# Loading the first key head's weights together with x, slice by slice, in an attention and feed-forward kernel

**Trace summary.** The page is one execution under the profiler, slowest core; times in us unless marked ns, Lnnn a source line. Parts: engine busy times, 40 slices in busy tenths (PEclk is TensorE's granted clock), DMA queues, the critical chain, the costliest instruction groups (busy, mean ns, idle before and its releaser), DMA issues.

```text
span 274.1 us, 4319 instructions; the slowest of 8 cores (255.7 to 274.1 us)
## 1 busy us (share of the span) xinstructions
PE 255.8 (93%) x1539; PEld 232.0 (85%) x1539; DVE 200.6 (73%) x315; ACT 151.1 (55%) x327; POOL 80.7 (29%) x97
## 2 busy tenths in 40 slices
PE   5699989989999999899999999999999999999990
PEld 1599878988898798789998999888789999999980
DVE  2468989988989989988988847747655258576445
ACT  3366578368388478378557735456433256646211
POOL 0013446554264474354451414403300000000001
PEclk9689999999999999998888888888888888888887
DMA  6998524242345534543253410453121156786002
GB/s 144 290 302 233 176 78 116 79 144 88 115 153 155 153 119 154 154 155 115 77 192 117 140 55 0 153 150 99 42 77 48 32 172 146 277 211 166 0 0 77
DMA packets 12261, 35.30 MB, mean 129 GB/s; under 512 B 1488, under 2 KB 2128, under 8 KB 12240
## 3 DMA queue, kind: packets, MB, share of 16 engines
q1 hardware_dynamic: 12240, 35.03, 42.8%
HBM read 34.50 MB, written 0.52 MB: 128 GB/s over the span
## 4 chain that ended last, share of the span: by engine, by line
PE 67%; DVE 15%; ACT 8%; issue 6%; DMA 3%; SPq 1%; ACTq 0%; DVEq 0%
PE ps_out L373 7%; PE ps_out L374 7%; PE ps_out L375 7%; PE ps_proj L373 6%; PE ps_proj L374 6%; PE ps_proj L375 6%; PE ps_proj L426 6%; PE ps_scores L439 4%; ACT probs L678 3%; DMA x_raw<-x_cols 3%; ACT w_hi L643 2%; DVE w_lo L838 2%; PE ps_o L374 2%; PE ps_o L373 2%; PE ps_o L375 2%
## 5 line engine op out<-in xcount | busy, mean ns | idle before, releaser
L838 DVE TENSOR_TENSOR w_lo<-w_raw,w_hi 128x1024 fp32r<-128x1024 f32 (+2 forms) x67 | 78.1, 1174 | 13.1 <-ACT w_hi L643 13.1
L643 ACT ACTIVATE w_hi<-w_raw 128x1024 fp32r<-128x1024 f32 (+2 forms) x74 | 65.6, 914 | 3.2 <-DMA w_raw<-weights 2.7
L799 POOL TENSOR_TENSOR swapped<-swapped,cos_sin 128x512 f32<-128x512 f32 (+1 forms) x24 | 29.2, 1216 | 72.4 <-ACT swapped L664 72.4
L678 ACT ACTIVATE probs<-ps_scores,exp_bias 128x128 f32<-128x128 f32 x64 | 22.7, 366 | 39.1 <-DVE exp_bias L920 39.1
L373 PE MATMUL ps_proj<-x_hi,w_hi 128*128 128x256 f32 (+1 forms) x128 | 39.9, 312 | 0.8 <-DVE by_cos L874 0.4
L809 POOL TENSOR_SCALAR_AFFINE_SELECT masked<-pt_hi 128x512 fp32r<-128x512 f32 x32 | 28.9, 927 | 36.9 <-ACT pt_hi L685 36.9
L374 PE MATMUL ps_proj<-x_lo,w_hi 128*128 128x256 f32 (+1 forms) x128 | 38.1, 298 | 0.0
L375 PE MATMUL ps_proj<-x_hi,w_lo 128*128 128x256 f32 (+1 forms) x128 | 38.1, 298 | 0.0
L373 PE MATMUL ps_out<-w_hi,o_hi 128*128 128x512 f32 x64 | 27.5, 430 | 0.0
L374 PE MATMUL ps_out<-w_lo,o_hi 128*128 128x512 f32 x64 | 27.0, 421 | 0.0
L375 PE MATMUL ps_out<-w_hi,o_lo 128*128 128x512 f32 x64 | 27.0, 421 | 0.0
(11 more groups left out here) (139 smaller groups left out, 620.3 us busy)
## 6 DMA issues: line engine op xcount, KB each, us to landing
w_raw<-weights SPq DMA_DIRECT2D x47, 512.0 KB, 4.1
w_raw<-weights SPq DMA_DIRECT2D x16, 256.0 KB, 3.6
w_raw<-weights SPq DMA_DIRECT2D x11, 320.0 KB, 5.0
x_raw<-x_cols SPq DMA_DIRECT2D x4, 192.0 KB, 5.2
rows<-x_rows SPq DMA_DIRECT2D x1, 512.0 KB, 12.4
out<-rows SPq DMA_DIRECT2D x2, 256.0 KB, 2.3
cos_sin<-rope SPq DMA_DIRECT2D x1, 384.0 KB, 8.6
outside_sb<-outside SPq DMA_DIRECT2D x1, 256.0 KB, 12.3
```

The costliest lines, as they stand in the source:

```text
L643: act.activation(w_hi[:, split_slot(chunk), 0:wide], w_raw[:, raw_slot(chunk), 0:wide], ACT.Copy).then_inc(w_hi_done, 1)
L678: e = act.activation(place, merged_row, ACT.Exp, bias=exp_bias[:, s:s + 1], scale=SCALE, accum_out=sums[:, s:s + 1])
L799: pool.tensor_tensor(part, part, table, ALU.mult).then_inc(by_sin_done, 1)
L838: dve.tensor_tensor(out_, full, hi, ALU.subtract).then_inc(done, 1)
```

**Timings so far.**

| what | value |
|---|---|
| time, median of 3 runs | 259.27 us (258.91 to 259.83) |
| profiled execution, slowest core (core 4) | span 274.1 us |
| cores 0, 1, 6, 7 in that execution | span 258.1, 255.7, 257.2, 256.3 us |
| PE, DVE, ACT, POOL busy (core 4) | 93%, 73%, 55%, 29% |
| chain that ended last (core 4) | PE 67%, DVE 15%, ACT 8%, issue 6%, DMA 3% |
| DMA share of core 0, 8 to 10 and 10 to 13 us | 0.96 and 1.01 |
| granted TensorE clock of core 0, 5 to 8, 10 to 13 and 16 to 22 us | 1.00, 0.50, 1.00 |
| matmuls of cores 0, 1, 6, 7 from 13 to 16 us | 19, 27, 21, 28 |

**Reference program.**

```python
q, k, v = x @ wq, x @ wk, x @ wv                    # 32, 8, 8 heads of 128
q, k = rope(q, pos), rope(k, pos)
scores = q . k * 128 ** -0.5                        # allowed: j <= i and j > i - 128
x = layernorm(x + softmax(scores) @ v @ wo)
h1, h3 = x @ w1.T + 2 * (x @ a1.T) @ b1.T, x @ w3.T + 2 * (x @ a3.T) @ b3.T
g = silu(h1) * h3
x = layernorm(x + g @ w2.T + 2 * (g @ a2.T) @ b2.T)
```

**Modification.** The key head's weights for dimension slice k are appended to slice k of x in DRAM, so each of four transfers brings 512 columns (256 KB) and the key head has no chunk of its own. One split of a slice makes the parts of both. The key head's products are issued slice by slice, with 4, 3 and 3 warm-up matmuls after the first high product of slices 0, 1 and 2. The raw tile of x moves to memory that later holds the attention output.

```diff
+LEAD_WARM_UPS = (4, 3, 3)
+LED = SEEN + HEAD
-        return [("k", 0), ("v", 0)] + [("q", n) for n in range(LEAD)] + [("k", 1)]
+        return [("v", 0)] + [("q", n) for n in range(LEAD)] + [("k", 1)]
-SPLIT_LIMITS = {-1: 8, 0: 2, 1: 2, 2: 2, UNITS - 1: 1}
+SPLIT_LIMITS = {-1: 7, 0: 2, 1: 2, 2: 2, UNITS - 1: 1}
@@ SyncE
-            sp.dma_start(x_raw[:, 0, :], x_cols[:, 0, :]).then_inc(x_loaded[0], 16)
+            for k in range(KD):
+                sp.dma_start(x_raw[:, k, :], x_cols[k, :, :]).then_inc(x_loaded[k], 16)
             load_w(0)
-            for k in range(1, KD):
-                sp.dma_start(x_raw[:, k, :], x_cols[:, k, :]).then_inc(x_loaded[k], 16)
-            load_w(1)
             sp.dma_start(cos_sin[:, :, :], rope).then_inc(rope_loaded, 16)
-            load_w(2)
-            load_w(3)
-            load_w(4)
+            for c in range(1, RAW_SLOTS):
+                load_w(c)
@@ TensorE
+            def warm_up(times):
+                for _ in range(times):
+                    pe.matmul(ps_scores[:, 0:BANK], ones[:, 0:P], ones[:, :], start=True, stop=True)
+            def project_first():
+                ps = ps_proj[0][:, 0:SEEN]
+                def with_lo(k):
+                    pe.wait_ge(x_split, k + 1)
+                    w_hi_k, w_lo_k = x(k, slice(SEEN, LED))
+                    pe.matmul(ps, w_hi_k, x_lo[:, k, 0:SEEN], start=False, stop=False)
+                    return pe.matmul(ps, w_lo_k, x_hi[:, k, 0:SEEN], start=False, stop=k == KD - 1)
+                for k in range(KD):
+                    pe.wait_ge(x_hi_done, k + 1)
+                    pe.matmul(ps, x_hi[:, k, SEEN:LED], x_hi[:, k, 0:SEEN], start=k == 0, stop=False)
+                    if k < KD - 1:
+                        warm_up(LEAD_WARM_UPS[k])
+                    if k:
+                        with_lo(k - 1)
+                with_lo(KD - 1).then_inc(fill_done, 1)
-            for _ in range(WARM_UPS):
-                pe.matmul(ps_scores[:, 0:BANK], ones[:, 0:P], ones[:, :], start=True, stop=True)
-            for fill in fills_of(-1):
+            warm_up(WARM_UPS)
+            project_first()
+            for fill in fills_of(-1)[1:]:
                 project(fill)
@@ ScalarE and VectorE, the same in both
-            split_x(0)
+            for k in range(KD):
+                split_x(k)
             split_w(SPLITS[-1][0])
-            for k in range(1, KD):
-                split_x(k)
-            split_w(SPLITS[-1][1])
@@ host
+        lead = np.concatenate([seen.reshape(SEEN, KD, P).transpose(1, 2, 0), wk[:, 0:HEAD].reshape(KD, P, HEAD)], axis=2)
-                  "x_cols": seen.reshape(SEEN, KD, P).transpose(2, 1, 0),
+                  "x_cols": lead,
```

More of the change, by code:

```diff
@@ L205, in attention_and_ffn @@
         masked = sb(ctx, "masked", [P, 4, BANK], f32r)
+        raw_ctx = ExitStack()
+        x_raw = sb(raw_ctx, "x_raw", [P, KD, LED])
+        raw_ctx.close()
         o_hi = sb(ctx, "o_hi", [P, 2, BLOCKS, BANK], f32r)
@@ L223, in attention_and_ffn @@
         start = nc.sbuf_bytes_remaining
-        x_raw = sb(x_ctx, "x_raw", [P, KD, SEEN])
-        x_hi = sb(x_ctx, "x_hi", [P, KD, SEEN], f32r)
-        x_lo = sb(x_ctx, "x_lo", [P, KD, SEEN], f32r)
+        x_hi = sb(x_ctx, "x_hi", [P, KD, LED], f32r)
+        x_lo = sb(x_ctx, "x_lo", [P, KD, LED], f32r)
         x_bytes = start - nc.sbuf_bytes_remaining
@@ L315, in splits_after @@
         def splits_after(n):
-            return SPLITS[-1][2 + sum(AFTER_FILL[:n]):2 + sum(AFTER_FILL[:n + 1])]
+            return SPLITS[-1][1 + sum(AFTER_FILL[:n]):1 + sum(AFTER_FILL[:n + 1])]
         def drains_of(u):
@@ L423, in project @@
                         for k, (a, b) in enumerate(operands):
-                            if f == 0 and n < 2:
-                                pe.wait_ge((x_hi_done, x_split)[n], k + 1)
                             mm = pe.matmul(ps[:, cols], a[a_part], b[b_part], start=(n, k) == (0, 0), stop=(n, k) == (2, KD - 1))
```

**Effect.** Run time stayed within half a per cent, down by 0.41%.

| | before | after |
|---|---|---|
| time, median of 12 runs | 259.36 us | 258.31 us |
| ratio, 95% interval | | 0.9959 (0.9945 to 0.9972) |
| profiled execution, its own time / span | not recorded / 274.1 us | 261.76 / 260.0 us |
| start of the values' products, mean of 8 cores | 12.54 us | 10.72 us |
| start of the first scores, mean of 8 cores | 26.75 us | 25.42 us |

The last four rows are read from the timelines of the profiled executions, one of each kernel; on which chip that of the kernel before ran is not on record.

A forecast was written before the change was run, and what follows sets the result against it. The first 16 us were taken as bound by arrival of x and first weights, then by TensorE at low clock. 1.0 + 0.8 + up to 0.4 us, about 2.0, from 259.27 gave 257.2 us; range 256.1 to 259.0.

The forecast's parts named there:

- The last slice comes a few tenths sooner.: Transfers of x: one fewer, but the same 1 MB ahead of the value chunk; last slice at most a few tenths sooner.
- The key head ends near 11.3 us, the values start at 11.9, a gain of 1.0 us plus up to 0.4 for the transfers.: Prologue: three to five key-head products behind the last slice instead of nine or more; key head ends 11.3 instead of 12.9.
- The gaps are filled, and the clock stays up.: Gaps between slices of x: warm-up matmuls fill them, so TensorE's clock should be up by the last slice.
- At the high clock the values' products save 1.1 us, less 0.3: a second gain of 0.8 us.: Values' first twelve products: up to 0.42 us saved per group of four, 1.1 in all, less 0.3 for low weights.
- A lead of the prologue lasts to the end.: After the prologue: a lead seems to last; core 1 ended 2.4 us sooner than core 0, and TensorE is 93% busy.
- The starting point.: Kernel before: the forecast subtracts from 259.27 us, using a prologue where the values start only at 12.89 us.
- The way to slower.: Gaps between slices: clock still falls, ten warm-ups take twice as long and delay the key head; 259.9 us, slower 0.07.

**Why half of the gain came.**

The change made the kernel 1.05 us faster (259.36 to 258.31 us), and 257.2 us had been forecast. The main cause of the gain is that fewer of the first key head's products stand behind the last slice of x, and at the high clock, so that the value products start sooner: at 10.72 instead of 12.54 us on the mean of eight cores of one profiled execution each. Part of this 1.8 us is scatter. With only the three first query transfers halved, which come behind the value chunk, the kernel before started its values at 11.91 us; on that chip the changed kernel without its warm-ups between the slices started them at 10.91 us, a gain of 1.0 us. The main cause of the missing half is that the weights did not come sooner by as much as TensorE did. The first query chunk's split began at 12.89 us on the mean (12.61 without one late core), and at 13.48 and 13.64 us on the two cores of the kernel before that waited for it. TensorE caught up with the stream of transfers and waited for it: when the transfers of the first three query chunks were cut to half, the changed kernel was 0.64 us faster. The rest of the missing 1.0 us is laid to the core from which the sum was made; that is argued from spans, and no run shows it.

- **"The last slice comes a few tenths sooner."** This was too small. On core 0 the split of the last slice began at 8.30 us, and before at about 9.3 us, as the second of two in a run from 8.86 us; on the mean of eight cores it began at 7.89 instead of 8.95 us. Two other executions with the old order of transfers had 8.40 and 8.50 us, so about 0.5 us of it stands clear of scatter. The value chunk behind it came sooner too, its split beginning at 9.79 instead of 10.91 us on core 0 and at 9.56 instead of 10.45 us on the mean.
- **"The key head ends near 11.3 us, the values start at 11.9, a gain of 1.0 us plus up to 0.4 for the transfers."** The mechanism was right. The key head's last product on core 0 began at 9.98 us, and the values started at 10.90 us instead of 12.89, more than forecast; on one chip, the gain on the mean was 1.0 us. With three to five products behind the last slice instead of nine or more, the wait for the value chunk ended last on six of eight cores.
- **"The gaps are filled, and the clock stays up."** Right on seven of eight cores of the profiled execution: once risen, at 5.4 to 7.5 us, the granted clock stayed at 1.00 through the prologue, and four products of 256 columns took 0.63 us instead of 1.06. The Trainium skill, "TensorE: Matmul & The Clock Gate", section "What's actually happening", says that activity releases the array from 1.2 to 2.4 GHz; the trace agrees. On the eighth core the clock fell again after a wait of 2.46 us for a transfer. With the warm-ups taken out of the change, a core's mean span fell by 0.40 ± 0.22 us against the kernel before; with warm-ups alone, by 0.46 ± 0.17 us; with both, by 0.82 ± 0.23 us. So the new transfers and order give about half and the clock the other, as far as these errors allow.
- **"At the high clock the values' products save 1.1 us, less 0.3: a second gain of 0.8 us."** This is the step that failed. The products were faster, but the stretch from the values' start to the first scores did not get shorter: 14.70 us after (14.22 without the one late core) and 14.36 us on a second chip, against 14.22 before. The time went into new waits. On core 0 ScalarE waited for the first query chunk (0.86 us) and for the third (1.36 us), and 0.30 us of the latter reached TensorE; on core 3 the first query chunk cost TensorE 2.46 us. Only the weights' low part had been counted, not the chunks that come next. When the transfers of the first three query chunks were cut to half, the same stretch was 13.83 to 13.91 us on all cores of two executions, and the kernel 0.64 us faster than the full change on the same chip (272.86 against 273.50 us). The same cut in the kernel before brought no difference that can be measured (ratio 0.9981, 0.9951 to 1.0011; core span 256.70 ± 0.12 against 256.78 ± 0.10 us). The term was also too large for a typical core: from 14.50 to 13.85 us core 0 could have won 0.65 us, but the mean core, with 14.22 us before, only 0.37 us. A row that told of the waits stood in the profile before: a DMA share of 0.96 to 1.01 from 8 to 13 us. The Trainium skill, "DMA: Bandwidth & Descriptors", section "Issuing engines are not separate DMA queues", says that transfers of all issuing engines interleave on the same 16 DMA engines, by which issuing from a second engine would not have helped; no run here tried it.
- **"A lead of the prologue lasts to the end."** Nearly right. From the first scores to the end it was 229.7 to 230.7 us before and 230.5 to 230.9 us after on cores 0, 1, 6 and 7, so the lead lasts but for some 0.5 us, whose cause was not looked into.
- **The starting point.** The sum was made on core 0, whose span of 258.1 us was the longest of four undisturbed ones; there the low clock lasted from 8.5 to 15.3 us, and on core 1 only from 8.6 to 12.0 us. A typical core had 256.8 us and less to win, and the mean core won 0.82 us.
- **The way to slower.** Warm-ups that run at the low clock and delay the products did occur with warm-ups alone, eight in the first gap: 3.27 us of them, and values at 13.24 us on one core. With four in the gap it did not decide the time.

**What to carry to other kernels.**

Where a prologue is fed by a full stream of transfers, a stage that ends sooner gains only up to the next chunk's arrival: list when each chunk lands before and ask which of them the sooner stage will meet. A gain on the last-arriving slice (fewer products behind it, the clock held by filler matmuls) is real, but both parts end at that bound. Take a start-up sum from several cores, as the slowest one of a single execution overstates what a typical core can win, and starts from more than one execution: here the same products started 0.6 us apart in two executions of the old order.

**What the runs showed of the hardware.**

The clock can fall after a short wait. In the full change on a second chip, core 3 had a single idle stretch of 1.42 us behind products at full rate, and its granted clock was 0.50 from 11.2 to 14.6 us:

```profile
9.11 0.34 PE L408 MATMUL ps_proj<-x_hi,x_lo 128*128 128x384 f32 x1
10.87 1.00 PE L449 MATMUL ps_proj<-w_hi,x_hi 128*128 128x256 f32 x4 [1.42 <-ACT w_hi L666]
11.66 1.06 PE L449 MATMUL ps_proj<-w_hi,x_lo 128*128 128x256 f32 x4
```

A wait as long did not always do it. Core 1 of the change without its warm-ups between the slices waited 1.52 us behind products at full rate, and stayed at 1.00:

```profile
9.73 0.34 PE L408 MATMUL ps_proj<-x_hi,x_lo 128*128 128x384 f32 x1
11.58 0.74 PE L449 MATMUL ps_proj<-w_hi,x_hi 128*128 128x256 f32 x4 [1.52 <-ACT w_hi L666]
12.16 0.63 PE L449 MATMUL ps_proj<-w_hi,x_lo 128*128 128x256 f32 x4
```

When the clock first rises scatters as well: with the same eight warm-ups from 1.52 us on, and different waits behind them, the trace has the granted clock at 1.00 from 4.2 us on in one execution and only from 13.9 us on in another. Core 3 of the kernel before is one of three such late ones, and its products ran at half rate up to 13.4 us:

```profile
12.46 1.05 PE L426 MATMUL ps_proj<-w_hi,x_hi 128*128 128x256 f32 x4
...
13.82 0.63 PE L426 MATMUL ps_proj<-w_lo,x_hi 128*128 128x256 f32 x4
```

And transfers of one program scatter: in one execution the first query chunk's split, which follows its landing, began at 12.72 us on core 0 and at 14.88 us on core 3, and that one chunk made the slowest core of the chip.
